# Where passed channels are loaded in the opening and the closing of a binary convolution block, and which engine issues the first mixed loads

**Trace summary.** One profiled execution on the slowest core, in us unless ns is written; L12 is line 12 of the kernel. 1 busy time (PEld: TensorE's weight loads), 2 busy tenths in 40 slices (PEclk: granted clock), 3 DMA queues, 4 the chain that ended last, 5 costly groups with the idle time before them and its releaser, 6 DMA issues. The chain is left out here.

```text
span 500.1 us, 6751 instructions
## 1 busy us (share of the span) xinstructions
PE 460.5 (92%) x2628; PEld 254.5 (51%) x2628; DVE 450.2 (90%) x361; ACT 422.1 (84%) x227; POOL 134.6 (27%) x131
## 2 busy tenths in 40 slices
PE   5979799999999999999999999999999999999570
PEld 2445355555555555555555555555555555555330
DVE  4758789999989999999999999999999999899474
ACT  2488969999798989979889989989899989888954
POOL 1011042333322322233332322233332233134220
PEclk9999899999999999999999999999999999999977
DMA  7999999999999999999999999999999999999997
GB/s 304 424 422 424 427 424 428 414 389 408 431 429 420 407 405 409 418 429 378 433 425 399 424 429 389 431 424 425 420 407 427 426 411 427 425 425 425 428 427 323
DMA packets 24428, 206.84 MB, mean 414 GB/s; under 512 B 3296, under 2 KB 3296, under 8 KB 12512
## 3 DMA queue, kind: packets, MB, share of 16 engines
q1 hardware_dynamic: 12352, 103.95, 50.9%
q0 software_dynamic: 7168, 51.38, 24.5%
q10 hardware_dynamic: 4896, 51.38, 24.3%
HBM read 103.95 MB, written 102.76 MB: 413 GB/s over the span
## 5 line engine op out<-in xcount | busy, mean ns | idle before, releaser
L454 PE MATMUL conv<-packed,signs 128*128 128x392 f16 x2304 | 413.1, 335 | 21.6 <-DVE packed L316 11.4
L454 PEld LDWEIGHTS conv<-packed,signs 128*128 128x128 f16 x2304 | 222.5, 98 | 201.5 <-issue 37.3
L633 POOL TENSOR_SCALAR main<-main,t 128x1568 f32<-128x1568 f32 x58 | 94.9, 1636 | 285.0 <-DVE packed L316 279.3
L331 DVE SCALAR_TENSOR_TENSOR main<-conv,t,main 128x1568 f32<-128x1568 f32 x64 | 118.2, 1848 | 5.7 <-PE conv L464 5.2
L323 DVE SCALAR_TENSOR_TENSOR main<-low_conv,t,main 128x1568 f32<-128x1568 f16 x64 | 117.9, 1843 | 4.0 <-ACT low_conv L526 4.0
L526 ACT ACTIVATE low_conv<-conv 128x1568 f16<-128x1568 f32 x64 | 94.1, 1470 | 28.0 <-PE conv L454 27.8
L568 ACT ACTIVATE high<-main,t 128x3136 f32<-128x3136 f32 x32 | 93.1, 2908 | 15.3 <-DVE main L338 15.3
L590 ACT ACTIVATE main<-main,t 128x3136 f32<-128x3136 f32 x30 | 87.0, 2900 | 2.9 <-DVE main L338 2.2
L316 DVE TENSOR_TENSOR packed<-upper,lower 128x1680 f16<-128x1680 f16 x64 | 66.2, 1034 | 7.6 <-issue 0.9
L338 DVE TENSOR_SCALAR main<-main,t 128x3136 f32<-128x3136 f32 (+1 forms) x37 | 67.6, 1828 | 1.4
L534 ACT ACTIVATE upper<-main,t 128x1624 f16<-128x1624 f32 x31 | 50.9, 1641 | 19.3 <-DMA main<-x 18.9
(11 more groups left out here) (43 smaller groups left out, 20.5 us busy)
## 6 DMA issues: line engine op xcount, KB each, us to landing
main<-x SPq DMA_DIRECT2D x31, 1568.0 KB, 13.2
out<-main ACTq DMA_DIRECT2D x30, 1568.0 KB, 12.6
pass<-x SPq DMA_DIRECT2D x32, 784.0 KB, 13.1
main<-x SPq DMA_DIRECT2D x32, 784.0 KB, 10.1
out<-high POOLq DMA_DIRECT2D x32, 784.0 KB, 8.6
out<-pass POOLq DMA_DIRECT2D x32, 784.0 KB, 11.6
out<-main ACTq DMA_DIRECT2D x4, 784.0 KB, 5.2
main<-w SPq DMA_DIRECT2D x2, 576.0 KB, 8.5
```

Source lines behind the costliest of these rows:

```text
L331: nc.vector.scalar_tensor_tensor(out=x_up, in0=bank_view(buffers(k, n)[0]), scalar=gain[:, k:k + 1], in1=x_up, op0=ALU.mult, op1=ALU.add). ...
L454: ins = nc.tensor.matmul(conv[b][:, chunk * BANK:chunk * BANK + CHUNK], signs[k][:, tap * P:(tap + 1) * P], window[:, :, 0:SIDE], start=(t ...
L633: return nc.gpsimd.tensor_scalar(part, part, high[:, 1:2], low[:, 1:2], ALU.min, ALU.max)
```

**Timings so far.**

| | before |
|---|---|
| median of 3 runs | 503.79 us (502.46 to 505.46) |
| the profiled execution | 501.85 us, span 500.1 us |
| PE, VectorE, ScalarE, GpSimd busy | 92%, 90%, 84%, 27% of the span |
| bytes moved | 206.84 MB, mean 414 GB/s |
| issue to landing, median: active, mixed, passed load | 13.2, 10.1, 13.1 us |
| issue to landing, median: main, high, passed store | 12.6, 8.6, 11.6 us |

**Task.**

```python
def binarize(x): return jnp.where(x >= 0, 1.0, -1.0)
def bconv3x3(x, w): return conv(binarize(x), binarize(w), padding=1)      # NCHW, OIHW
x_act, x_idle = x[:, :P], x[:, P:]                                        # P = 128
out = hardtanh(bn(bconv3x3(x_act, w1), bn1...) + x_act)
x_idle = x_idle + move0_bias
out = channel_shuffle(concatenate([out, x_idle]))
x_act2, x_idle2 = out[:, :P], out[:, P:]
out = hardtanh(bn(bconv3x3(x_act2, w2), bn2...) + x_act2)
x_idle2 = x_idle2 + move1_bias
return channel_shuffle(concatenate([out, x_idle2]))
```

**Modification.** In the opening eight passed channels are loaded instead of four (numbered by image, 0 to 7). Those of images 0 and 1 go into the two halves of main tile 7, once the weights' signs are taken; images 2 to 7 fill the six pass tiles. The active channels of images 0 to 6 are all requested in the opening; those of image 7 are requested at step 2, once passed channels 0 and 1 are stored from that tile. ScalarE instead of SyncE issues the mixed loads of images 0, 1 and 2, after it has taken the lower signs of a later image. The parameters are loaded behind the first half of image 0. The passed channels of the last six images go into the halves of main tiles 0, 1 and 2, once images 24, 25 and 26 have been stored from them. The tables of steps are changed to suit. Each borrowed half has semaphores of its own.

```diff
--- before.py
+++ after.py
@@ -37,8 +37,12 @@
 HIGH_SLOTS = 2
 PASS_SLOTS = 6
 AHEAD = 3
-AHEAD_AT_START = 5
-PASS_AT_START = 4
+
+MIXES_AT_START = 3
+
+
+EARLY = 2
+LATE = 6
 WARM_UP = 24
 WARM_GAP = 8
 FILL = 12
@@ -105,17 +109,25 @@
 
 
 def high_slot(it, c):
-    return c % HIGH_SLOTS, it * (MAIN_SLOTS // HIGH_SLOTS) + c // HIGH_SLOTS
-
-
-
-
-PASS_LOADS = {1: (4, 5), 2: (6,), 3: (7, 8), 4: (9,), 5: (10,), 7: (11,), 8: (12,), 10: (13,), 11: (14,),
-    13: (15,), 15: (16,), 16: (17,), 18: (18,), 19: (19,), 21: (20,), 23: (21,), 24: (22,), 26: (23,),
-    27: (24,), 28: (25,), 29: (26, 27), 30: (28, 29), 31: (30, 31)}
-PASS_ADDS = {1: (0, 1), 2: (2, 3), 3: (4, 5, 6), 4: (7,), 5: (8,), 6: (9,), 7: (10,), 9: (11,), 10: (12,),
-    12: (13,), 13: (14,), 15: (15,), 17: (16,), 18: (17,), 20: (18,), 21: (19,), 23: (20,), 25: (21,),
-    26: (22,), 28: (23,), 29: (24,), 30: (25,), 31: (26, 27), 32: (28, 29), 33: (30, 31)}
+    return c % HIGH_SLOTS, c // HIGH_SLOTS
+
+
+def borrowed_slot(n):
+
+    if n < EARLY:
+        return MAIN_SLOTS - EARLY // 2 + n // 2, n % 2
+    late = n - (IMAGES - LATE)
+    return None if late < 0 else (IMAGES - MAIN_SLOTS + late // 2, late % 2)
+
+
+
+
+PASS_LOADS = {3: (8,), 4: (9,), 5: (10,), 6: (11,), 7: (12,), 8: (13,), 10: (14,), 12: (15,), 13: (16,),
+    15: (17,), 17: (18,), 18: (19,), 20: (20,), 22: (21,), 23: (22,), 25: (23,), 27: (24,), 28: (25,),
+    29: (26, 27), 30: (28, 29), 31: (30, 31)}
+PASS_ADDS = {1: (0, 1, 2), 2: (3, 4), 3: (5, 6, 7), 5: (8,), 6: (9,), 7: (10,), 8: (11,), 9: (12,),
+    10: (13,), 12: (14,), 14: (15,), 15: (16,), 17: (17,), 19: (18,), 20: (19,), 22: (20,), 24: (21,),
+    25: (22,), 27: (23,), 29: (24,), 30: (25,), 31: (26, 27), 32: (28, 29), 33: (30, 31)}
 
 
 def binary_block(nc, x, w1, w2, params, out):
@@ -180,6 +192,9 @@
         high_out = [sem(f"high_out{s}") for s in range(HIGH_SLOTS)]
         pass_in = [sem(f"pass_in{s}") for s in range(PASS_SLOTS)]
         pass_out = [sem(f"pass_out{s}") for s in range(PASS_SLOTS)]
+        borrowers = [n for n in range(IMAGES) if borrowed_slot(n)]
+        borrowed_in = {n: sem(f"borrowed_in{n}") for n in borrowers}
+        borrowed_out = {n: sem(f"borrowed_out{n}") for n in borrowers}
         s_lanes0 = sem("s_lanes0")
         s_lanes = sem("s_lanes")
         upper_ready = [sem(f"upper_ready{k}") for k in (1, 2)]
@@ -202,18 +217,27 @@
         def rows(tile, first, count, pitch=SIDE):
             return tile[:, first * pitch:(first + count) * pitch]
 
+        def pass_place(n):
+
+            if borrowed_slot(n):
+                home, half = borrowed_slot(n)
+                return rows(main[home % MAIN_SLOTS], half * HROWS, HROWS), borrowed_in[n], borrowed_out[n], 0
+            slot, turn = n % PASS_SLOTS, (n - EARLY) // PASS_SLOTS
+            return pass_tile[slot][:, :], pass_in[slot], pass_out[slot], turn
+
         def bank_view(k):
             return conv[k][:, :].rearrange("p (c n) -> p c n", n=BANK)[:, :, 0:CHUNK]
 
         def chunk_view(ap):
             return ap.rearrange("p (c n) -> p c n", n=CHUNK)
 
+        def mixed_channels(n):
+            return x[n:n + 1, P:P + HALF, :].rearrange("o i q -> (o i) q")
+
         block = ctx.enter_context(nc.Block())
 
         @block.sync
         def _(sp):
-            sp.dma_start(par[:, :], params).then_inc(s_par, 16)
-
             def load_act(it, c, reused=True):
                 slot, turn = main_slot(it, c)
                 if reused:
@@ -223,55 +247,74 @@
                 sp.dma_start(main[slot][:, :], src).then_inc(act_in[slot], 16)
 
             def load_pass(n):
-                slot, turn = n % PASS_SLOTS, n // PASS_SLOTS
-                if turn:
-
-                    sp.wait_ge(pass_out[slot], turn * 16)
+                tile, loaded, stored, turn = pass_place(n)
+                if n >= IMAGES - LATE:
+
+                    home = borrowed_slot(n)[0]
+                    sp.wait_ge(main_out[home % MAIN_SLOTS], home // MAIN_SLOTS * 16 + 16)
+                elif turn:
+
+                    sp.wait_ge(stored, turn * 16)
                 src = x[n:n + 1, P + HALF:2 * P, :].rearrange("o i (h q) -> (o i h) q", h=2)
-                sp.dma_start(pass_tile[slot][:, :], src).then_inc(pass_in[slot], 16)
+                sp.dma_start(tile, src).then_inc(loaded, 16)
 
             def load_mix(it, c):
-                slot, turn = main_slot(it, c)
-
-                sp.wait_ge(moved, image(it, c) + 1)
-                src = x[bass.ds(image(it, c), 1), P:P + HALF, :].rearrange("o i q -> (o i) q")
-                sp.dma_start(main[slot][1::2, :], src).then_inc(mix_in[slot], 16)
+                n, slot = image(it, c), main_slot(it, c)[0]
+
+                sp.wait_ge(moved, n + 1)
+                sp.dma_start(main[slot][1::2, :], mixed_channels(n)).then_inc(mix_in[slot], 16)
 
 
             first = x[0:1, 0:P, :].rearrange("o (a i) q -> (o i) a q", a=2)
             split = (HROWS + 1) * SIDE
             sp.dma_start(main[0][:, 0:split], first[:, :, 0:split]).then_inc(s_first, 16)
+            sp.dma_start(par[:, :], params).then_inc(s_par, 16)
             sp.dma_start(raw_w[0], w1).then_inc(s_w[0], 16)
             sp.dma_start(main[0][:, split:PIX], first[:, :, split:PIX]).then_inc(act_in[0], 16)
             load_act(0, 1, reused=False)
             sp.dma_start(raw_w[1], w2).then_inc(s_w[1], 16)
-            for c in range(2, AHEAD_AT_START):
-                load_act(0, c, reused=False)
-                load_pass(c - 2)
-            load_pass(PASS_AT_START - 1)
+            load_act(0, 2, reused=False)
+            load_pass(2)
+            load_act(0, 3, reused=False)
+
+            sp.wait_ge(s_signs[0], 1)
+            sp.wait_ge(s_signs[1], 1)
+            load_pass(0)
+            load_pass(1)
+            load_act(0, 4, reused=False)
+            load_pass(3)
+            load_pass(4)
+            load_act(0, 5, reused=False)
+            load_pass(5)
+            load_act(0, 6, reused=False)
+            load_pass(6)
+            load_pass(7)
 
             it = 0
             for c in range(IMAGES + 1):
                 leaving = image(it, c - 1)
-                if leaving is not None:
+                if leaving is not None and leaving >= MIXES_AT_START:
                     load_mix(it, c - 1)
                 for n in PASS_LOADS.get(c, ()):
                     load_pass(n)
-                ahead = c + AHEAD_AT_START - 1 if c < MAIN_SLOTS - AHEAD else c + AHEAD
-                if image(it, ahead) is not None and c > 0 and not (c < MAIN_SLOTS - AHEAD and ahead >= MAIN_SLOTS):
-                    if ahead == MAIN_SLOTS - 1:
-
-                        sp.wait_ge(s_signs[0], 1)
-                        sp.wait_ge(s_signs[1], 1)
-                    load_act(it, ahead, reused=ahead >= MAIN_SLOTS)
+                if 2 <= c < 2 + EARLY // 2:
+
+                    sp.wait_ge(borrowed_out[2 * c - 4], 16)
+                    sp.wait_ge(borrowed_out[2 * c - 3], 16)
+                    load_act(it, MAIN_SLOTS - EARLY // 2 + c - 2, reused=False)
+                ahead = c + AHEAD
+                if image(it, ahead) is not None and ahead >= MAIN_SLOTS:
+                    load_act(it, ahead)
 
             for s in range(HIGH_SLOTS):
                 sp.wait_ge(high_out[s], 16 * (IMAGES // HIGH_SLOTS))
             for s in range(PASS_SLOTS):
-                sp.wait_ge(pass_out[s], 16 * len(range(s, IMAGES, PASS_SLOTS)))
+                sp.wait_ge(pass_out[s], 16 * len(range(EARLY + s, IMAGES - LATE, PASS_SLOTS)))
+            for n in borrowers:
+                sp.wait_ge(borrowed_out[n], 16)
             for s in range(MAIN_SLOTS):
 
-                sp.wait_ge(main_out[s], 16 * (IMAGES // MAIN_SLOTS + in_halves(IMAGES - MAIN_SLOTS + s)))
+                sp.wait_ge(main_out[s], 16 * sum(1 + in_halves(n) for n in range(s, IMAGES, MAIN_SLOTS)))
 
         @block.vector
         def _(dve):
@@ -569,16 +612,19 @@
                                          bias=high_add).then_inc(moved, 1)
                 if c > 0 and image(it, c + 1) is not None:
                     lower_signs_of(c + 1)
+                if leaving is not None and leaving < MIXES_AT_START:
+
+                    act_engine.wait_ge(moved, leaving + 1)
+                    act_engine.dma_start(main[leaving][1::2, :], mixed_channels(leaving)).then_inc(mix_in[leaving], 16)
                 if is_last(leaving):
 
                     round_low(1, last, reused=True)
                 if now is not None:
                     round_low(0, now, reused=not isinstance(now, int) or now > 0)
                 for n in PASS_ADDS.get(c, ()):
-                    slot, turn = n % PASS_SLOTS, n // PASS_SLOTS
-                    act_engine.wait_ge(pass_in[slot], turn * 16 + 16)
-                    nc.scalar.activation(pass_tile[slot][:, :], pass_tile[slot][:, :], ACT.Identity,
-                                         bias=pass_add).then_inc(pass_added, 1)
```

(10 more changed lines are left out.)

**Effect.** Run time went up by 0.70%.

The kernel after takes 508.22 us (median of 20 runs, 503.96 to 518.39), the kernel before 503.42 us (20 runs, 501.99 to 505.75). The ratio is 1.0070, 95% interval 1.0051 to 1.0089: slower by 0.7%, 3.5 us. Four runs after, of 512.19 us and more, count as slow and are left out of the ratio; the median of the other 16 is 507.3 us, which is why the ratio says less than the 4.8 us between the two medians above. The profiled execution after took 508.91 us with a span of 507.0 us; that of before had a span of 500.1.

The account below looks back on a forecast made before the run. PE was taken to bound the middle (98 of 100 us busy, some DMA slack), transfers the opening and end. About 4 us won in the opening, about 3 surviving: 503.8 - 3.3 = 500.5 us, range 496.5 to 505.0.

Parts of the forecast that it names:

- The mixed load that passes by the queue: Opening: second mixed load, issued by ScalarE, lands in time; removes 2.9 us and most of 1.4 us slow clock, about 4.
- The eight early passed channels only deepen a queue that is full anyway: Opening and middle: eleven loaded by step 5 in either kernel, counts equal from step 27; the middle's bytes do not change.
- nothing gained, up to 1 us lost: End: last six passed loads wait for main stores, last mixed load stands behind them; net 0 to 1 us lost.
- relief for the steps before: Near the end: mixed and active loads of steps 29 and 30 lose a competitor; no separate size given.
- About 3 of the 4 us survive the middle: Middle: with a DMA that is nearly full, about 3 us of the opening's 4 us gain were expected to survive.
- The strongest case on the other side: DMA idle near 455, last mixed load 4 us later, opening's gain lost to full DMA: 507 us; slower overall given 0.14.

**Why the prediction was wrong.**

**The main cause.** The change made the kernel 3.5 us slower (ratio 1.0070; medians 508.22 and 503.42 us) by two new waits, about 4 us together, and the one thing it won was not carried to the end. In the opening ScalarE stopped for passed channels that had not landed (7.7 us of waiting), and at the end VectorE waited for the mixed channels of two images instead of one (6.7 us instead of 4.5). With both causes taken out (two adds one step later, the last six passed channels back in pass tiles) the kernel took 502.85 us, ratio 0.9986 (0.9964 to 1.0008), clear of the 1.0051 to 1.0089 of the full change; with either one alone taken out it was 1.0034, each with an interval that overlaps both of these.

**The mixed load that passes by the queue: right.** The prediction said that ScalarE's issue lets the second mixed load overtake SyncE's backlog and saves about 4 us. In the trace after, VectorE's wait of 2.87 us is gone and PE stays at full clock (its granted clock from 50 to 62.5 us is 1.00 instead of 0.87). With this edit alone on the kernel before the copy of image 3 came 4.4 us earlier, measured from image 2's. Two sizes were off without harm: ScalarE issued the load as soon as the copy had ended, not 1.6 us later, and its three loads landed after 8.8 us (median), not 7 to 8. The Trainium skill, "DMA: Bandwidth & Descriptors", section "Queues, rings and completion order", says that each DMA engine takes turns between the queues that have work, a packet at a time; the trace agrees, as the load issued at 41.60 us in the otherwise empty queue was there when VectorE asked at 51.37, while SyncE's own queue was still at its passed channels until 68.8 us.

**"The eight early passed channels only deepen a queue that is full anyway": the step that failed.** The prediction asked whether the bytes of the middle change, not who waits for the last bytes of the opening. Passed channels 6 and 7 are asked for at 22 us, but the DMA engines are full at about 424 GB/s. Up to the landing of passed channel 7 they have to move seven active loads (11.2 MB), eight passed (6.4), the weights (1.2), and from the other queues three mixed loads, three high stores and five or six pass stores (about 9): some 28 MB, by this estimate 66 us. In the trace they had moved 27.8 MB when it was used at 68.76 (405 GB/s up to there). The tables have ScalarE add to channels 5, 6 and 7 in step 3, reached at 57.84 us; before, it added to 4, 5 and 6 there, from 58.28 us on, without a wait. Passed channel 6 was even asked for at 43.7 us in the kernel before and was in place by about 61.3; asked for 22 us earlier, behind the active channels of images 5 and 6, it came at 64.7. ScalarE works in order, so it stood 5.34 and 2.39 us with the signs and the rounding behind it; PE idled 6.49 us and came back at the lower of its two clock levels (a granted clock of 0.50 from 73.3 to 76 us, which is 1.2 instead of 2.4 GHz; four products in 1.49 instead of 0.83 us). The 7.7 us of waiting turn a gain of 4.4 into a loss of 3.5. When only these two adds moved one step later, image 3's copy came 7.6 us earlier and the ratio to the kernel before fell from 1.0070 to 1.0034 (0.9998 to 1.0069; 504.28 us).

**The end, "nothing gained, up to 1 us lost": the right mechanism, sized too small.** The prediction set a small loss against relief for the steps before. That relief isn't shown: the step between the copies of images 28 and 29 took 14.4 us instead of 15.4, but 14.2 with the six loads back in pass tiles and 14.1 with ScalarE's issue alone. The last two pairs of passed loads are asked for 8 to 12 us later, at 450.5 and 460.3 us (3.4 us of that is the kernel's own lag). They are then issued only 4.7 and 7.6 us ahead of the last two mixed loads in the same queue, before 13.2 and 12.1 us. VectorE waits 2.52 us for image 30 and 4.17 for image 31, before only 4.50 for image 31, and PE's clock is low for longer in between: 0.77 of full speed on average over the last 47 us, 0.84 in the 43 us before the end of the kernel before. From the last copy to the end it takes 42.0 us instead of 38.5. With the six back in pass tiles it took 38.4, and 37.3 when the two adds were moved as well. In the times the late loads are worth 1.3 to 2.4 us.

**"About 3 of the 4 us survive the middle": wrong too.** The middle was read as bound by PE, at 98 of 100 us busy, with some DMA time slack, as 417 GB/s is less than the 433 of the best slice. But in the same row the DMA engines' busy share is 1.01. With ScalarE's issue alone the lead over the kernel before shrank from 2.8 us at image 3 to 1.1 at image 24 and was not measurable at the end (502.36 against 503.28 us, ratio interval 0.9949 to 1.0004). ScalarE and VectorE of that kernel waited more for transfers: 24.4 us for active and mixed channels from 100 to 450 us, 18.8 in the kernel before. Leaving out 19.1 MB of the middle's traffic made the kernel before 5.1 us faster (498.78 against 503.86 us), so the transfers cost it time in the middle. In that light kernel the same edit kept 4.4 of 5.5 us to image 24 and made the kernel 2.05 us faster. These leads are read from one execution each and the ratio intervals of the light pair overlap, so that the full DMA engines ate the lead is the likely cause and not a proved one. In the full change with the two adds moved back, most of the lead went in another place that the trace shows: the mixed channels of image 3, the first that SyncE loads again, were asked for at 68.47 us and came at 81.75. VectorE waited 2.5 us, PE idled 2.6, its clock fell, and 4.2 of 4.6 us were gone two images later.

**The strongest case on the other side** named the late passed loads and the opening's gain lost in the full DMA, and came to 507 us. That it lies near the measured time is partly luck. The last mixed channels did come late, 14.2 us from issue to use instead of 9.5. But the opening's gain was lost first of all to ScalarE's wait, which it did not name. The DMA engines were not idle at 455 us as it said (their share was 1.02 from 450 to 460 us); they were least busy from 88 to 101 us, at 322 GB/s and a share of 0.87, after the 7.7 us of waiting.

**Left open.** The kernels with the new tables of steps were later in the middle than those with the old ones (with the two adds moved 3.5 us behind the kernel before at image 24, with the last six passed channels back as well 1.4, where ScalarE's issue alone was 1.1 ahead); whether the passed loads, one step earlier there, are the cause was not tried. Whether the mixed load of image 3 would be in time if ScalarE issued it too was not tried either. Nor is it shown why the runs after scatter by 14 us. One execution, of the kernel with the six passed channels back in pass tiles, hints at it: with PE slow at step 2 everything came 4 us later, the channels had landed and ScalarE waited 0.56 us only, so how much is lost may hang on small shifts of the opening.

**What to carry to other kernels.**

A load asked for early is not there early when the DMA engines are full: here its landing came out as the bytes moved up to it over the rate (28 MB at 424 GB/s, 66 us estimated, 68.8 measured), and the first engine that works in order and uses it before that time stops everything behind it. Before moving loads forward, write that time beside the step at which an in-order engine will ask. And ask of a lead won in one stage whether the next stage has room on both of its bounds: here a PE at 98% beside a DMA share of 1.0 left too little.

**What the runs showed of the hardware.**

Moving three loads of 0.8 MB from SyncE's queue to ScalarE's, with no byte saved, won 4.4 us locally, in two kernels with different traffic behind the opening. The Trainium skill, "DMA: Bandwidth & Descriptors", section "Issuing engines are not separate DMA queues", says that all issuing engines end on the same 16 DMA engines; the rates agree (427 GB/s at a DMA share of 1.02 from 50 to 62.5 us, in the kernel before and in the one with ScalarE's issue alone). The same section says that issuing on several engines saves only the time of issuing; the measurement decides, and here the finish of a step moved by 4.4 us. What changed is which bytes come first: 12.4 us from issue to use behind SyncE's backlog (42.39 to 54.77), less than 9.8 us in a queue of its own (41.60 to 51.37, without a wait).
